# Softmax attention: one PSUM bank for projections and turns, four for row scores, and the value products in two groups per two steps

## The diff under test

The row scores get four PSUM banks, used in turn over all tiles (before, three, picked by the tile's place in its step). The banks `ps_build` and `ps_turn` become one, `ps_misc`, and the seven kinds of uses in eight steps (the turn of the normalised input, the projections to q, k and v, the turns of the maxima and of the output) are moved so that one falls into each step, with new waits for the read of the use before. The groups of products with the values, at tiles 2 and 4 of each step, become one group after tile 3. Layer norm starts one step earlier and its last part is spread over two steps; ScalarE's and GpSimd's work on q and k moves to other steps. The scratch output of the row reductions goes to an unused part of `probs`. Left out below are the renamed banks at their other uses, the first step (-20 for -19), the removed lines of GpSimd that moved, and shifts of set-up work.

```diff
--- before.py
+++ after.py
@@ -280,19 +280,22 @@
         ln_var = sb("ln_var", [128, TILES])
         ln_rstd = sb("ln_rstd", [128, TILES])
         row_max = sb("row_max", [128, 2, TILES, HL])
-        summed_rows = sb("summed_rows", [128, 3, T], BF16)
+
+
+        summed_rows = lambda n: probs[:, 0, n, 1280:1536].bitcast(BF16)
         max_left = sb("max_left", [128, TILES, HL])
         max_parts = sb("max_parts", [128, TILES, PARTS, HL], BF16)
         max_rows = sb("max_rows", [PARTS * HL, T], BF16)
         y_cols = sb("y_cols", [128, T])
         y_recip = sb("y_recip", [128, TILES * HL])
         y_norm = sb("y_norm", [128, TILES * HL, D])
-        ps_max = [ps(f"ps_max{n}", [128, 512]) for n in range(3)]
+        ps_max = [ps(f"ps_max{n}", [128, 512]) for n in range(4)]
         ps_exp = [ps(f"ps_exp{n}", [128, 512]) for n in range(2)]
         ps_pv = ps("ps_pv", [128, 512])
-        ps_build = ps("ps_build", [128, 512])
-        ps_turn = ps("ps_turn", [128, 512])
-        turn_bf = ps_turn[:, :].bitcast(BF16)
+
+
+        ps_misc = ps("ps_misc", [128, 512])
+        misc_bf = ps_misc[:, :].bitcast(BF16)
 
         ones_set = sem("a_ones_set")
         ones_stacked = sem("a_ones_stacked")
...
@@ -404,8 +407,28 @@
 
             @block.gpsimd
             def _(pool):
+                def subtract_high(b, n):
+
+                    pool.wait_ge(qk_full_done, 4 * b + 2 * n + 2)
+                    pool.sem_inc(g.passed_pool, 1)
+                    pool.tensor_tensor(qk_full[:, n, :], qk_full[:, n, :], parts[:, b % 2, n, 0, :], ALU.subtract)\
+                        .then_inc(left1_done, 1)
+
+                def subtract_middle(b, n):
+
+                    pool.wait_ge(mid_done, 2 * b + n + 1)
+                    pool.sem_inc(g.passed_pool, 1)
+                    pool.tensor_tensor(parts[:, b % 2, n, 2, :], qk_full[:, n, :], parts[:, b % 2, n, 1, :], ALU.subtract)\
+                        .then_inc(low_done, 1)
+
                 def step(i, s):
-                    b = falls(i, s, 8, -18, NB)
+                    b = falls(i, s, 8, -12, NB)
+                    if b is not None:
+                        subtract_high(b, 1)
+                    b = falls(i, s, 8, -11, NB)
+                    if b is not None:
+                        subtract_middle(b, 1)
+                    b = falls(i, s, 8, -19, NB)
                     if b is not None:
 
                         pool.wait_ge(mv_done, upto(i, 2, b + 1))
...
@@ -438,15 +452,12 @@
                             .then_inc(masked, 1)
                         d3 = two[:, :, 896:1024]
                         pool.affine_select(out=d3, in_=d3, pattern=[[0, 2], [1, 128]], **tri).then_inc(masked, 1)
-                    for n in range(2):
-                        b = falls(i, s, 8, -14 + n, NB)
-                        if b is not None:
-
-                            pool.wait_ge(mid_done, upto(i, 4, 2 * b + n + 1))
-                            pool.sem_inc(g.passed_pool, 1)
-                            pool.tensor_tensor(parts[:, b % 2, n, 2, :], qk_full[:, n, :], parts[:, b % 2, n, 1, :],
-                                               ALU.subtract)\
-                                .then_inc(low_done, 1)
+                    b = falls(i, s, 8, -14, NB)
+                    if b is not None:
+                        subtract_high(b, 0)
+                    b = falls(i, s, 8, -13, NB)
+                    if b is not None:
+                        subtract_middle(b, 0)
                     u = falls(i, s, 4, 7, NU)
                     if u is not None:
                         pool.wait_ge(y_norm_done, upto(i, 4, u + 1))
...
@@ -489,37 +500,36 @@
                             act.wait_ge(max_rows_done, upto(i, 4, u + 1))
                             act.dma_start(q_stack[u % 4][ROWS:MROWS, :, :], max_rows[:, :])\
                                 .then_inc(max_stacked[u % 2], 16)
-                        b = falls(i, s, 8, -15, NB)
-                        if n == 1 and b is not None:
-                            act.wait_ge(xn_turned, upto(i, 2, b + 1))
+                        b = falls(i, s, 8, -16, NB)
+                        if n == 2 and b is not None:
+                            act.wait_ge(xn_turned, b + 1)
 
                             act.wait_ge(v_done, upto(i, 2, b - 1))
-                            act.activation(xn_t[:, b % 2, :], ps_build[:, :], ACT.Copy).then_inc(xn_t_done, 1)
+                            act.activation(xn_t[:, b % 2, :], ps_misc[:, :], ACT.Copy).then_inc(xn_t_done, 1)
                         for m in range(2):
-                            b = falls(i, s, 8, -14 + m, NB)
-                            if n == 1 and b is not None:
-                                act.wait_ge(qk_done, upto(i, 4, 2 * b + m + 1))
-
-                                act.wait_ge(low_done, upto(i, 4, 2 * b))
+                            b = falls(i, s, 8, -14 + 2 * m, NB)
+                            if n == 3 - m and b is not None:
+                                act.wait_ge(qk_done, 2 * b + m + 1)
+
+                                act.wait_ge(low_done, 2 * b)
                                 for f in range(2):
                                     act.wait_ge(stacked[f], upto(i, 2 * 16 * STACK_DMAS, 16 * STACK_DMAS * (b - 1)))
-                                act.activation(parts[:, b % 2, m, 0, :], ps_build[:, :], ACT.Identity,
+                                act.activation(parts[:, b % 2, m, 0, :], ps_misc[:, :], ACT.Identity,
                                                bias=g.qk_bias[:, m:m + 1]).then_inc(qk_full_done, 1)
-                            if n == 2 and b is not None:
-                                act.activation(qk_full[:, m, :], ps_build[:, :], ACT.Identity,
+                            if n == 4 - m and b is not None:
+                                act.activation(qk_full[:, m, :], ps_misc[:, :], ACT.Identity,
                                                bias=g.qk_bias[:, m:m + 1]).then_inc(qk_full_done, 1)
+                            b = falls(i, s, 8, -13 + 2 * m, NB)
+                            if n == 3 - m and b is not None:
+                                act.wait_ge(left1_done, 2 * b + m + 1)
+                                act.activation(parts[:, b % 2, m, 1, :], qk_full[:, m, :], ACT.Copy).then_inc(mid_done, 1)
                     u = falls(i, s, 4, 5, NU)
                     if u is not None:
 
                         act.wait_ge(pv_done, upto(i, 8, 2 * u + 2))
                         act.wait_ge(y_turned, upto(i, 4, u))
                         act.activation(y_cols[:, :], ps_pv[:, :], ACT.Copy).then_inc(y_cols_done, 1)
-                    for n in range(2):
-                        b = falls(i, s, 8, -14 + n, NB)
-                        if b is not None:
-                            act.wait_ge(left1_done, upto(i, 4, 2 * b + n + 1))
-                            act.activation(parts[:, b % 2, n, 1, :], qk_full[:, n, :], ACT.Copy).then_inc(mid_done, 1)
-                    if s == -13:
+                    if s == -11:
                         act.wait_ge(low_done, 2)
                         stack_keys(act, 0)
                     u = falls(i, s, 4, -3, NU)
...
@@ -557,11 +567,11 @@
 
                         dve.wait_ge(max_step, upto(i, 16, 4 * (u - 1)))
                     dve.wait_ge(rows_scored, upto(i, PP * 16, PP * p + n + 1))
-                    bank = ps_max[n % 3]
+                    bank = ps_max[(PP * p + n) % 4]
 
                     def block(hl, j, col):
                         w = 128 * (j + 1)
-                        return dve.tensor_tensor_reduce(summed_rows[:, n % 3, col:col + w], bank[:, col:col + w],
+                        return dve.tensor_tensor_reduce(summed_rows((PP * p + n) % 4)[:, col:col + w], bank[:, col:col + w],
                                                         g.mask_neg[:, T - w:T], 1.0, LOWEST, ALU.add, ALU.max,
                                                         row_max[:, u % 2, j, hl:hl + 1])
 
...
@@ -625,27 +635,28 @@
                             for j in range(TILES):
                                 last = dve.bn_aggr(ln_mv[:, j, :], ln_stats[:, j, :])
                             last.then_inc(mv_done, 1)
-                        b = falls(i, s, 8, -17, NB)
-                        if b is not None and n > 0:
-
-                            j = n - 1
-                            if j == 0:
-                                dve.wait_ge(rstd_done, upto(i, 2, b + 1))
-
-                                dve.wait_ge(xn_turned, upto(i, 2, b))
-                            last = dve.tensor_scalar(xn[:, j, :], x_slot(g, i, b)[:, j, :], ln_mv[:, j, 0:1],
-                                                     ln_rstd[:, j:j + 1], ALU.subtract, ALU.mult)
-                            if j == TILES - 1:
-                                last.then_inc(xn_done, 1)
-                        b = falls(i, s, 8, -4, NB)
```

(120 more changed lines are left out.)

## The program it belongs to

```python
x = x + attn_a(layernorm(x), W, b)

def attn_a(x, W, b):                      # B, T, C = 16, 512, 128; H = 16 heads; D = 8
    qkv = jnp.einsum('btc,oc->bto', x, W) + b
    q, k, v = jnp.split(qkv, 3, axis=-1)  # each to (B, H, T, D)
    att = jnp.einsum('bhtd,bhsd->bhts', q, k) / math.sqrt(D)
    att = jnp.where(causal, att, -jnp.inf)
    att = jax.nn.softmax(att, axis=-1)
    y = jnp.einsum('bhts,bhsd->bhtd', att, v)
    return y.transpose(0, 2, 1, 3).reshape(B, T, C)
```

## The kernel as it stood

| what | before |
|---|---|
| time, median of 3 (lowest to highest) | 1703.53 us (1699.69 to 1707.5) |
| the profiled execution: its own time, its span | 1700.91 us, 1699.2 us |
| busy over the span: PE, DVE, ACT, POOL | 1587.7, 1213.8, 921.8, 360.9 us |
| between 440 and 480 us: PE, DVE, ACT, POOL busy | 38.95, 35.23, 29.51, 19.26 us |
| granted clock of TensorE, mean of the span; between 440 and 480 us | 0.975; 1.00 |

### Profiler output for the unedited kernel

How to read it: one execution, slowest core, us unless ns; L and a number is a source line. 1 busy time by engine, 2 the same in 40 slices (tenths; PEclk the granted TensorE clock), 3 DMA queues, 4 the chain that set the end, 5 groups by cost and what they waited for, 6 DMA issues and landing times. The chain is left out here.

```text
span 1699.2 us, 40668 instructions
## 1 busy us (share of the span) xinstructions
PE 1587.7 (93%) x14759; PEld 932.1 (55%) x14759; DVE 1213.8 (71%) x4249; ACT 921.8 (54%) x1458; POOL 360.9 (21%) x532
## 2 busy tenths in 40 slices
PE   1799999999999997899999799999999996999999
PEld 0344444444444442566665477777777774666665
DVE  2788887888888882777777365666656655777775
ACT  1277776777777776343443355555555552434443
POOL 3144443444444433100001000000000001000000
PEclk9699998999999999899999799999999998999999
DMA  3646444444543430000000000000000000000000
GB/s 65 115 76 99 78 66 59 69 64 67 71 64 60 67 49 2 1 1 0 0 0 0 1 2 2 3 2 3 2 2 3 2 2 2 1 25 0 25 25 26
DMA packets 59972, 50.97 MB, mean 30 GB/s; under 512 B 8108, under 2 KB 58268, under 8 KB 59804
## 3 DMA queue, kind: packets, MB, share of 16 engines
q1 hardware_dynamic: 57332, 47.06, 17.4%
q10 hardware_dynamic: 2472, 1.67, 0.6%
HBM read 5.87 MB, written 4.19 MB: 6 GB/s over the span
## 5 line engine op out<-in xcount | busy, mean ns | idle before, releaser
L564 DVE CUSTOM_DVE_ANT_0 summed_rows<-ps_max,mask_neg 128x512 bf16<-128x512 f32 (+3 forms) x1024 | 449.7, 485 | 91.6 <-PE ps_max L667 89.0
L485 ACT ACTIVATE probs<-ps_exp 128x512 f32<-128x512 f32 x640 | 362.2, 597 | 149.2 <-PE ps_exp L691 140.1
L667 PE MATMUL ps_max<-k_stack,q_stack 72*128 72x512 bf16 (+3 forms) x1024 | 254.1, 313 | 34.9 <-DMA k_stack<-parts 24.3
L1311 DVE TENSOR_TENSOR l_attn<-l_ps_attn,causal 128x1024 f32<-128x1024 f32 x128 | 156.7, 1224 | 167.4 <-PE l_ps_attn L1409 167.3
L691 PE MATMUL ps_exp<-q_stack,k_stack 75*128 75x512 bf16 (+3 forms) x1024 | 248.9, 305 | 10.6 <-ACT probs L485 3.8
L944 ACT ACTIVATE f_silu<-f_ps_gate 128x512 f32<-128x512 f32 x160 | 95.7, 598 | 227.6 <-PE f_ps_gate L1091 227.3
L667 PEld LDWEIGHTS ps_max<-k_stack,q_stack 72*128 72x128 bf16 x1024 | 81.9, 99 | 225.3 <-DVE row_max L564 153.9
L1077 PEld LDWEIGHTS f_ps_out<-w_down,f_hidden 128*128 128x128 f32 x1280 | 165.0, 191 | 55.2 <-issue 38.4
L729 PE MATMUL ps_pv<-probs,v_aug 128*32 128x512 f32 (+3 forms) x2048 | 192.0, 448 | 1.6 <-POOL probs L440 1.5
L1077 PE MATMUL f_ps_out<-w_down,f_hidden 128*128 128x128 f32 x1280 | 171.2, 277 | 2.5 <-DVE x_all L1018 2.5
L1091 PE MATMUL f_ps_gate<-f_xn_t,w_gate 128*128 128x512 f32 x320 | 169.1, 611 | 0.0
(11 more groups left out here) (150 smaller groups left out, 2191.7 us busy)
## 6 DMA issues: line engine op xcount, KB each, us to landing
q_stack<-parts SPq DMA_DIRECT2D x288, 64.0 KB
k_stack<-parts SPq DMA_DIRECT2D x279, 64.0 KB
out_x<-x_all SPq DMA_DIRECT2D x3, 1024.0 KB, 5.1
x_all<-in_L_attn_a_x SPq DMA_DIRECT2D x3, 256.0 KB, 11.8
q_stack<-max_rows ACTq DMA_DIRECT2D x32, 24.0 KB
k_stack<-parts ACTq DMA_DIRECT2D x9, 64.0 KB
out_x<-x_all SPq DMA_DIRECT2D x1, 512.0 KB, 3.2
out_x<-x_all SPq DMA_DIRECT2D x2, 256.0 KB, 3.0
```

Source lines behind the costliest of these rows:

```text
L485: act.activation(dst, src, ACT.Exp, scale=SCALE).then_inc(exp_done, 1)
L564: return dve.tensor_tensor_reduce(summed_rows[:, n % 3, col:col + w], bank[:, col:col + w], g.mask_neg[:, T - w:T], 1.0, LOWEST, ALU.add, ...
L667: return pe.matmul(bank[:, col:col + 128 * (j + 1)], qs[0:ROWS, hl, 128 * j:128 * j + 128], ks[0:ROWS, hl, 0:128 * (j + 1)], start=True, s ...
L1311: dve.tensor_tensor(attn[:, u % 2, k].rearrange("p r j t -> p (r j) t"), ps_attn[:, :, :].rearrange("p r (j t) -> p (r j) t", j=TILES), g. ...
```

## Expected

Softmax attention binds, its engines waiting on each other with none full. Overlapping gains from grouping (at most 45 us) and row banks, less ScalarE's pause and shared-bank waits, net 35 us: 1668 us, range 1636 to 1698 us.

## Measured

Run time went up by 1.8%.

The changed kernel is slower. It takes 1733.8 us (median of 4 runs, 1726.92 to 1741.65) against 1701.61 us of the kernel before on the same chip: a ratio of 1.018, 95% interval 1.015 to 1.022. The profiled execution spans 1725.2 us (before, 1699.2). It is one of two that took 1727 us at a mean granted clock of 0.968 and 0.970; the other two took 1740.42 and 1741.65 us at 0.959 and 0.962, so the profile shows less half clock than the median has. The attention's last exponential ends at 692.2 us, before at 670.3 us, which is 22 of the 26 us.

The account below looks back on a forecast made before the run.

Parts of the forecast that it names:

- a TensorE saving: Attention's value products: each group costs about 0.35 us beside its products; one fewer per step saves at most 45 us over 128 steps.
- the net: Attention, per step: overlapping gains from grouping and row banks, less ScalarE's longer pause and shared-bank waits, leave 0.27 us, 35 us total.
- the wait for VectorE: Row-score loads in attention: four row banks remove part of the 122.8 us wait; VectorE's floor leaves 0.56 us per step.
- The price on the other side: Attention: ScalarE starves and the shared bank stalls TensorE 0.5 us per step, adding 0.1 us or more; about 1718 us; slower 0.08.

## Review

### Why the prediction was wrong

Forecast was 1668 us, faster by 2 per cent; measured was 1733.8 us, slower by 1.8 per cent.

**The main cause.** Joining the four groups of value products per two steps into two makes the kernel slower, and the rest of the change loses nothing without it. With four groups put back the changed kernel took 1701.75 us, the time of before within half a per cent; with the two groups alone put into the kernel before it took 1727.63 us, 1.6 per cent more. The reason is the pair of PSUM banks that ScalarE's exponentials are fed from: with a third one (taken from the row scores) the kernel with long groups and three row banks fell from 1736.93 to 1694.23 us. With three banks for ScalarE two groups are no longer the slower order: eight steps (one batch element) take 36.32 us at the full clock with two groups and 36.53 with four, where with two banks they take 38.38 and 37.44 us. (The times, 1694.23 and 1713.35 us, differ by more, and most of that is the clock.)

**The wrong step: a TensorE saving was counted as time.** The mechanism failed here, and not only the number. The prediction read that each group costs TensorE some 0.35 us beside its products, took away one per step, and forecast 0.27 us per step as the net. The saving on TensorE is real: the group of 512 and 128 columns takes 1.22 us, where the two took 1.00 and 0.36 us (302.44 to 302.80 us in the trace), and one idle start of 0.2 us less comes on top, 0.34 us in all. But a plain step, one with no turn or projection in it, takes 3.92 us with two groups and 3.93 with four. What sets it is a ring: TensorE fills two banks, goes into the group, ScalarE empties both and waits (1.11 us), then TensorE waits for ScalarE to free banks (0.31, 0.21 and 0.26 us) before it can come to the next group. One engine's shorter work inside that ring became the same amount of waiting: TensorE's loads for column scores waited 30.0 us for ScalarE before and 81.5 us after, in 500 us. The steps with the turn of the maxima then pay more, 4.88 and 5.44 us against 4.42 and 4.69 us with four groups. A likely reason, not tested by itself, is that all of ScalarE's slack now lies in one piece, ahead of the last tile, while its copy of the maxima comes behind that tile.

**The second wrong step: the wait for VectorE.** TensorE's loads for row scores waited 122.8 us in 500 for VectorE, and the prediction took part of that as a gain of the four row banks. The wait fell to 18.9 us, but the banks had little part in that: in the changed kernel it was 92.6 us with four groups and four row banks, and 25.3 us with two groups and three row banks; with two groups alone put into the kernel before it was 79.0 us. No time came of it either way: eight steps take 38.38 us with four row banks and 38.44 with three. A load that waited while the value products ahead of it still streamed cost nothing here, and the 0.84 us of wait that the prediction read stood behind a group of 1.00 us that filled it. The lengths show it: before, the groups of 128, 256, 384 and 512 columns took 0.36, 0.57, 0.78 and 1.00 us to the next row load, with waits for VectorE of 0.20, 0.41, 0.62 and 0.84 us in them, and 640 columns took 1.22 us in the changed kernel with no wait for VectorE there, which is on the same line.

**The price on the other side was named and thought unlikely.** The prediction named ScalarE starving behind the longer groups, with a stall at the shared bank, as the way to the other side: 0.1 us or more per step, 1718 us, and 8 in 100 for a slower kernel. That was the mechanism, and its size was near: at the full clock the changed kernel loses 1.02 us in eight steps, 0.13 us per step, some 16 us over the 128 steps (an estimate). The rest of the 32 us is for the most part the clock, below. The waits for VectorE at the shared uses were there too: TensorE stood 35.1 us in 500 us at the turn of the maxima, against 18.3 us before. The move of the q projection directly ahead of the long group cost some 14 us, more than half of it at the full clock: one tile earlier the kernel took 1719.62 us, and eight steps 37.85 instead of 38.38 us. The single bank for turns and projections as such cost nothing that shows: with four groups the changed kernel is even with the one before.

**What it left out: the clock.** It has no term for it. Between 100 and 600 us the granted clock was 0.98 after and 0.99 before, with seven windows of half clock (0.50, 1.2 GHz) against one longer one; of the 19.7 us that 104 steps lost, 13.3 us is the schedule at the full clock and most of the other 6.4 us the clock. With three row banks and small matmuls put into TensorE's waits these windows went away, and eight steps took 38.93 us each time instead of 38.44 and 40.06 in turn. This speaks for how thinly TensorE was occupied just before, not on average: in the 5 us ahead of the half clock looked at closely its matmuls were busy for 4.15 us, though no single wait of its loads was longer than 0.8 us; with four groups and three column banks they were busy for 3.65 us of the 5 ahead of one of the ten half clocks, in a kernel that keeps them busy for 478 of 500 us. But it does not decide alone: with the q projection one tile earlier 3.9 us of 5 came in each batch element, and only two of them had a half clock behind it. The Trainium skill, TensorE: Matmul & The Clock Gate, in "A second HAM failure mode: psum-queue depth-cycling" (HAM is its name for what sets this clock), tells of a kernel in which short idle moments between groups of matmuls, at PSUM banks used in turn, make the clock go to and fro. The trace agrees in the two levels, 0.50 and 1.00 with nothing between, and in that short idle moments were enough (none over 0.8 us in the 5 us ahead); the turn of banks alone does not bring it, as the changed kernel with four groups uses its banks in turn too and had no half clock between 100 and 600 us.

**What stays open.** Why the step with the second turn of the maxima takes 5.3 to 5.4 us with long groups or with three column banks, and 4.69 us with four groups and two, was not isolated; in it TensorE waits up to 1.3 us for VectorE's last part of the maxima. Nor was it found where exactly a half clock sets in: in the changed kernel it came five times at the q projection and twice at the projection to v, with three row banks always at the one to v.

### What to carry to other kernels

Before joining matmul groups to save their fixed cost, look at who lives on TensorE's output meanwhile: its banks times its time per bank (here two exponentials of 0.6 us) should cover the group and the tile behind it (here 1.2 us and more), or, as here, the saving turns into two waits in series. PSUM banks belong to the consumer with the shortest supply, not to the one with the largest total of waits: TensorE's waits for VectorE were the largest total before, and a fourth bank there gave 0.06 us in eight steps, the same bank at ScalarE 2.12 us. The eight banks are all there is to share (the Trainium skill, PSUM — Partial Sum Buffer, "PSUM: the matmul accumulator"; the kernel uses all eight), so undo each half of such a change by itself before judging it.

### What the runs showed of the hardware that was not expected

The granted clock can fall regularly in a kernel that keeps TensorE busy for over nine tenths of the time. With three row banks and long groups it fell to 0.50 (1.2 GHz) for 3.4 us in every second batch element, 78.5 us apart; with three column banks and four groups in nearly every batch element, which is most of the 19 us by which that kernel is slower than its twin with two groups, since at the full clock they differ by 0.2 us in eight steps. Just ahead of it the matmuls were busy for less than the average (4.15 of 5 us in the changed kernel, against 467 of 500). Schedules that are even at the full clock can so differ by a per cent in time.
